# Masking the diagonal score blocks on TensorE ahead of the row maxima

## The diff under test

A constant, `masked`, is made at the start: for each of four heads a 128 x 128 triangle in BF16 with 0 where a score counts and -2^127 on and above the diagonal. For a diagonal unit TensorE first multiplies the identity with this constant into the PSUM bank (128 rows, 512 columns), and the four score products are added to it. VectorE then takes the maxima of this unit straight from PSUM as it does for the other units. ScalarE's copy, GpSimd's masking of the copy and VectorE's maxima of the copy go, with the tile `diag` and its semaphores; a bank of scores is now always released by VectorE. The tile `tops` gets a fourth column that stays 0, the value of a masked score.

```diff
@@ -61,6 +61,7 @@
 FP8_MAX = 448.0
 TWO_ONES = float(np.array([0x3F803F80], np.uint32).view(np.float32)[0])
 FINE = 16.0
+HIDE = -float(2.0 ** 127)
@@ -120,10 +121,7 @@
 AU = attend_units()
 NSU, NAU = len(SU), len(AU)
 assert NSU == NAU
-NSD = sum(u[0] for u in SU)
-NSR = NSU - NSD
 HALF1 = max(n for n, u in enumerate(SU) if u[1] >= 4) + 1
-HALF1_R = sum(not u[0] for u in SU[:HALF1])
 LOWER = min(n for n, u in enumerate(SU) if u[3] < 4)
 AHALF1 = sum(u[0] for u in AU)
 PV = [(1, kb) for kb in KEY_ORDER] + [(0, kb) for kb in range(4)]
@@ -138,11 +136,6 @@
 PV_AT = (7, 10, 15, 19, 22, 26, 28, 29, 35, 38, 40, 42)
 assert all(at > units[-1] for at, units in zip(PV_AT, PV_UNITS))
 
-DIAG_DONE = [n for n, u in enumerate(SU) if u[0]][1::2]
-MASK_DELAY = 0
-MASK_AFTER = {min(n + MASK_DELAY, (HALF1 if n < HALF1 else NSU) - 1): k for k, n in enumerate(DIAG_DONE)}
-DIAG_DELAY = 4
-DIAG_AFTER = {min(n + DIAG_DELAY, (HALF1 if n < HALF1 else NSU) - 1): k for k, n in enumerate(DIAG_DONE)}
@@ -321,7 +314,8 @@
         k_op = sb("k_op", [P, OPS, G, C], BF16)
         v_op = sb("v_op", [P, 2, CB, G, 32])
         probs = sb("probs", [P, RING, PT])
-        diag = sb("diag", [P, 2, 2, G, P])
+        masked = sb("masked_scores", [P, G, P], BF16)
+        mask_f = sb("mask_f", [P, P])
         ident = sb("ident", [P, P])
         identb = sb("identb", [P, P], BF16)
         wrep = sb("wrep", [P, 3 * HE])
@@ -368,7 +362,7 @@
         x_dq = sb("x_dq", [P, PT])
         z = sb("z", [P, PB, D])
         th = sb("th", [P, PB, D])
-        tops = sb("tops", [P, 2, 4, G, 3])
+        tops = sb("tops", [P, 2, 4, G, 4])
         top = sb("top", [P, 2, 4, G])
         e0 = sb("e0", [P, 2, 2, 4, G])
         top_n = sb("top_n", [P, 2, 4, G])
@@ -405,8 +399,8 @@
                 v_full v_done v_copied vt_full scanned carry_done suf_full suf_done
                 xs_done half_done fine_done pos_done neg_done far_done xq_done xdq_done
                 count_set ffn_full z_done th_done sig_done gate_done
-                upper_loaded0 upper_loaded1 upper_loaded2 lower_loaded0 lower_loaded1 lower_loaded2 s_full diag_copied diag_masked
-                diag_reduced s_reduced
+                upper_loaded0 upper_loaded1 upper_loaded2 lower_loaded0 lower_loaded1 lower_loaded2 s_full 
+                s_reduced
                 top_ready negated e0_ready hi_ready res_ready mid_ready low_ready rows_full rows_copied rows_loaded
                 v_op_zero v_op_ready st_full exp_done masked pv_done sums_copied sums_full scaled_done num_done
                 den_inverted o_done ot_full ot_copied y_full y1_done y2_done y3_done stored""".split():
@@ -639,16 +633,6 @@
                         act.wait_ge(S["gate_done"], p)
                     act.activation(th[:, :, :], z[:, :, :], ACT.Tanh, scale=0.5).then_inc(S["th_done"], 1)
 
-            def diag_copy(n, t):
-
-                k = sum(v[0] for v in SU[:n])
-                act.wait_ge(S["s_full"], NSU * t + n + 1)
-                if k >= 4 or later(t):
-                    act.wait_ge(S["diag_reduced"], 4 * t + k // 2 - 1)
-                act.activation(diag[:, k // 2 % 2, k % 2, :, :],
-                               s_ps[:, buffer(n, t, SBANKS, NSU), :].rearrange("p (h k) -> p h k", h=G), ACT.Copy)\
-                    .then_inc(S["diag_copied"], 1)
-
             def weights0(half, par, t):
 
                 act.wait_ge(S["top_ready"], 2 * t + (1 if half else 2))
@@ -686,8 +670,6 @@
             def do(what, u, par, of):
                 if what == "AU":
                     exps(of[0], 2 * u + par)
-                elif what == "SU" and SU[of[0]][0]:
-                    diag_copy(of[0], 2 * u + par)
                 elif what == "WEIGHT":
                     weights0(of[0], par, 2 * u + par)
                 elif what == "READ" and of[0] == "rows":
@@ -797,16 +779,18 @@
                     pe.wait_ge(S[f"lower_loaded{t % OPS}"], 32 * (t // OPS + 1))
                 before, m = slot_before(n, t, SBANKS, NSU)
                 if before >= 0:
-
-                    count = sum(v[0] == SU[m][0] for v in SU[:m]) + 1
-                    if SU[m][0]:
-                        pe.wait_ge(S["diag_copied"], NSD * before + count)
-                    else:
-                        pe.wait_ge(S["s_reduced"], NSR * before + count)
+                    pe.wait_ge(S["s_reduced"], NSU * before + m + 1)
+                bank = s_ps[:, buffer(n, t, SBANKS, NSU), :]
+                if is_diag:
+                    if n == 0 and t == 0:
+                        pe.wait_ge(S["pool_const"], 7)
+                    pe.matmul(bank, identb[:, :], masked[:, :, :].rearrange("p h k -> p (h k)"), start=True,
+                              stop=False, skip_group_check=True)
                 w = nk * P
                 for c, h in enumerate(heads):
-                    mm = pe.matmul(s_ps[:, buffer(n, t, SBANKS, NSU), c * w:(c + 1) * w], q_op[0:MROW, t % OPS, h, P * i:P * (i + 1)],
-                                   k_op[0:MROW, t % OPS, h, P * k0:P * (k0 + nk)], start=True, stop=True)
+                    mm = pe.matmul(bank[:, c * w:(c + 1) * w], q_op[0:MROW, t % OPS, h, P * i:P * (i + 1)],
+                                   k_op[0:MROW, t % OPS, h, P * k0:P * (k0 + nk)], start=not is_diag, stop=True,
+                                   skip_group_check=is_diag)
                 mm.then_inc(S["s_full"], 1)
 
             def attend(n, u, par):
@@ -1030,27 +1014,15 @@
 
                 is_diag, i, heads, k0, nk = SU[n]
                 half = i // 4
-                if is_diag:
-                    return
-                r = n - sum(v[0] for v in SU[:n])
                 dve.wait_ge(S["s_full"], NSU * t + n + 1)
-                slot = 0 if k0 == 0 else 1
+                slot = 2 if is_diag else 0 if k0 == 0 else 1
                 dve.tensor_reduce(tops[:, half, i % 4, heads[0]:heads[-1] + 1, slot],
                                   s_ps[:, buffer(n, t, SBANKS, NSU), 0:len(heads) * nk * P].rearrange("p (h k) -> p h k", h=len(heads)),
                                   AX.X, ALU.max).then_inc(S["s_reduced"], 1)
 
-            def reduce_diag(k, t):
-
-                half, i = (1, 0) if k < 2 else (0, 0)
-                i = 2 * (k % 2)
-                dve.wait_ge(S["diag_masked"], 4 * t + k + 1)
-                dve.tensor_reduce(tops[:, half, i:i + 2, :, 2],
-                                  diag[:, k % 2, :, :, :], AX.X, ALU.max).then_inc(S["diag_reduced"], 1)
-
             def maxima(half, t):
                 n = 2 * t + (1 if half else 2)
-                dve.wait_ge(S["s_reduced"], NSR * t + (HALF1_R if half else NSR))
-                dve.wait_ge(S["diag_reduced"], 4 * t + (2 if half else 4))
+                dve.wait_ge(S["s_reduced"], NSU * t + (HALF1 if half else NSU))
                 if later(t):
                     dve.wait_ge(S["e0_ready"], n - 2)
                     dve.wait_ge(S["low_ready"], n - 2)
@@ -1078,8 +1050,6 @@
             def do(what, u, par, of):
                 if what == "SU":
                     reduce(of[0], 2 * u + par)
-                    if of[0] in DIAG_AFTER:
-                        reduce_diag(DIAG_AFTER[of[0]], 2 * u + par)
                 elif what == "MAX":
                     maxima(of[0], 2 * u + par)
                 elif what == "READ" and of[0] == "out":
@@ -1110,6 +1080,13 @@
             pool.tensor_copy(identb[:, :], ident[:, :]).then_inc(S["pool_const"], 1)
             pool.iota(count_i[:, :], pattern=[[-P, CB]], base=C, channel_multiplier=-1)\
                 .then_inc(S["pool_const"], 1)
+            pool.memset(mask_f[:, :], 0.0).then_inc(S["pool_const"], 1)
+            pool.wait_ge(S["pool_const"], 5)
+            pool.affine_select(out=mask_f[:, :], in_=mask_f[:, :], compare_op=ALU.is_gt, fill=HIDE, base=0,
+                               pattern=[[-1, P]], channel_multiplier=1).then_inc(S["pool_const"], 1)
+            pool.wait_ge(S["pool_const"], 6)
+            pool.tensor_copy(masked[:, :, :], mask_f[:, :].rearrange("p (h k) -> p h k", h=1)
+                             .to_broadcast([P, G, P])).then_inc(S["pool_const"], 1)
 
             pool.wait_ge(S["wrep_loaded"], 16)
             for m in range(3):
@@ -1161,14 +1138,6 @@
             def finish(stage, p):
                 if not later_than_loop(p):
                     products(pool, stage, p)
-
-            def mask_diag(k, t):
-
-                wait_apart(pool, S["diag_copied"], NSD * t + 2 * k + 2)
-                tile = diag[:, k % 2, :, :, :].rearrange("p i h k -> p (i h) k")
-                pool.affine_select(out=tile, in_=tile, compare_op=ALU.is_gt, fill=0.0, base=0,
-                                   pattern=[[0, 2 * G], [-1, P]], channel_multiplier=1)\
-                    .then_inc(S["diag_masked"], 1)
 
             def max_parts(half, t):
@@ -1215,8 +1184,6 @@
             def do(what, u, par, of):
                 if what == "AU" and of[0] in MASKED:
```

(2 more changed lines are left out.)

## The program it belongs to

```python
def attention(x, Wqkv, bqkv, Wr, br):             # x: layer norm of the input, 4 x 1024 x 128
    b, c, d = x.shape                             # 4, 1024, 128
    h, he = (H, HE)                               # 16 heads of 8
    xh = x.reshape(b, c, h, he).transpose(0, 2, 1, 3)
    qkv = jnp.einsum('bhce,ef->bhcf', xh, Wqkv) + bqkv
    q, k, v = jnp.split(qkv, 3, axis=-1)
    att = jnp.einsum('bhqe,bhke->bhqk', q, k) / jnp.sqrt(jnp.float32(he))
    mask = jnp.tril(jnp.ones((c, c), dtype=att.dtype), k=-1)
    att = jax.nn.softmax(att * mask, axis=-1)     # a masked score counts as 0
    out = jnp.einsum('bhqk,bhke->bhqe', att, v)
    out = out.transpose(0, 2, 1, 3).reshape(b, c, d)
    return out @ Wr + br

y = x + attention(layernorm(x), ...) * silu(ffn(layernorm(x), ...))   # ffn: a 128 x 128 product in FP8 values
```

## Where the time went without the edit

| | |
|---|---|
| median of three runs | 605.45 us (605.35 to 605.76) |
| profiled execution: time, span | 602.22 us, 600.4 us |
| mean granted TensorE clock in it | 0.961 of full speed |
| TensorE (PE) busy | 520.6 us, 87% of the span |
| VectorE (DVE) busy | 487.8 us, 81% |
| ScalarE (ACT) busy | 456.1 us, 76% |
| GpSimd (POOL) busy | 338.1 us, 56% |
| chain of waits that ended last | PE 61%, DVE 13%, ACT 10%, issue 10%, POOL 3% |

### Profiler output for the unedited kernel

One profiled execution on the slowest core, in us unless ns is written; L12 is line 12 of the kernel. 1 busy time (PEld: TensorE's weight loads), 2 busy tenths in 40 slices (PEclk: granted clock), 3 DMA queues, 4 the chain that ended last, 5 costly groups with the idle time before them and its releaser, 6 DMA issues.

```text
span 600.4 us, 12822 instructions
## 1 busy us (share of the span) xinstructions
PE 520.6 (87%) x4003; PEld 243.0 (40%) x4065; DVE 487.8 (81%) x854; ACT 456.1 (76%) x953; POOL 338.1 (56%) x695
## 2 busy tenths in 40 slices
PE   0527699999999999989999899989999899999994
PEld 0224253544344434544354434444354434443332
DVE  6878988898889888979899788978889788878513
ACT  0414269888997989877987789878987788788881
POOL 6450548627773667464954677474954736473641
PEclk9957579999999999999999999999999999999999
DMA  5068114202240306011420316021420303020001
GB/s 141 8 197 249 43 40 157 82 2 81 92 149 3 81 22 211 10 49 51 159 82 2 97 41 199 2 59 42 159 82 2 98 2 82 2 59 2 2 19 37
DMA packets 50884, 43.51 MB, mean 72 GB/s; under 512 B 4864, under 2 KB 50816, under 8 KB 50816
## 3 DMA queue, kind: packets, MB, share of 16 engines
q1 hardware_dynamic: 47600, 42.36, 23.5%
q10 hardware_dynamic: 3216, 0.33, 0.4%
HBM read 21.31 MB, written 20.97 MB: 70 GB/s over the span
## 4 chain that ended last, share of the span: by engine, by line
PE 61%; DVE 13%; ACT 10%; issue 10%; POOL 3%; DMA 1%; another core or an unknown queue 0%; ACTq 0%; POOLq 0%; DVEq 0%
PE pv_ps L841 18%; PE st_ps L822 16%; PE s_ps L808 15%; ACT probs L672 5%; DVE tops L1038 5%; PE mix_ps L738 4%; PE mix_ps L787 3%; PE mix_ps L750 2%; DVE xn L941 2%; POOL probs L1211 1%; ACT diag L648 1%; ACT top_t L662 1%; DVE scaled L1069 1%; POOL diag L1169 1%; ACT sums_t L679 1%
## 5 line engine op out<-in xcount | busy, mean ns | idle before, releaser
L672 ACT ACTIVATE probs<-st_ps 128x512 f32<-128x512 f32 (+2 forms) x624 | 321.1, 568 | 75.6 <-PE st_ps L822 56.3
L1038 DVE TENSOR_REDUCE tops<-s_ps 128x1 f32<-128x512 f32 (+4 forms) x496 | 293.8, 632 | 49.4 <-PE s_ps L808 45.9
L808 PE MATMUL s_ps<-k_op,q_op 96*128 96x128 bf16 (+3 forms) x1152 | 232.3, 281 | 17.3 <-DVE tops L1038 9.1
L822 PE MATMUL st_ps<-q_op,k_op 128*128 128x512 bf16 (+3 forms) x706 | 203.5, 325 | 1.0 <-ACT probs L672 0.4
L1211 POOL TENSOR_SCALAR_AFFINE_SELECT probs<-probs 128x128 f32<-128x128 f32 (+2 forms) x368 | 124.1, 349 | 112.8 <-ACT probs L672 109.8
L841 PE MATMUL pv_ps<-probs,v_op 128*32 128x512 f32 (+3 forms) x1536 | 163.6, 498 | 4.2 <-ACT probs L672 3.7
L808 PEld LDWEIGHTS s_ps<-k_op,q_op 96*128 96x128 bf16 x1152 | 99.8, 99 | 60.9 <-DVE tops L1038 23.0
L822 PEld LDWEIGHTS st_ps<-q_op,k_op 128*128 128x128 bf16 x768 | 67.9, 97 | 139.6 <-ACT probs L672 106.2
L648 ACT ACTIVATE diag<-s_ps 128x512 f32<-128x512 f32 x128 | 76.7, 599 | 14.1 <-PE s_ps L808 14.1
L1169 POOL TENSOR_SCALAR_AFFINE_SELECT diag<-diag 128x1024 f32<-128x1024 f32 x64 | 70.2, 1097 | 30.2 <-ACT diag L648 30.1
L1047 DVE TENSOR_REDUCE tops<-diag 128x8 f32<-128x1024 f32 x64 | 77.4, 1210 | 9.5 <-POOL diag L1169 9.5
(11 more groups left out here) (114 smaller groups left out, 449.1 us busy)
## 6 DMA issues: line engine op xcount, KB each, us to landing
split_dram<-qk_p SPq DMA_DIRECT2D x36, 384.0 KB, 3.5
q_op<-split_dram SPq DMA_DIRECT2D x32, 288.0 KB
k_op<-split_dram SPq DMA_DIRECT2D x32, 288.0 KB
x_all<-L_attn_x SPq DMA_DIRECT2D x4, 512.0 KB, 8.4
out<-y SPq DMA_DIRECT2D x8, 256.0 KB, 4.3
split_dram<-qk_p SPq DMA_DIRECT2D x6, 288.0 KB, 4.3
split_dram<-probs SPq DMA_DIRECT2D x6, 288.0 KB, 3.9
split_dram<-qk_p SPq DMA_DIRECT2D x6, 96.0 KB, 3.8
```

The source lines that it names most:

```text
L672: act.activation(probs[:, buffer(n, t, RING, NAU), 0:w], st_ps[:, buffer(n, t, STBANKS, NAU), 0:w], ACT.Exp, scale=SCALE)\
L808: mm = pe.matmul(s_ps[:, buffer(n, t, SBANKS, NSU), c * w:(c + 1) * w], q_op[0:MROW, t % OPS, h, P * i:P * (i + 1)], k_op[0:MROW, t % OPS, ...
L822: mm = pe.matmul(st_ps[:, buffer(n, t, STBANKS, NAU), c * nq:(c + 1) * nq], k_op[:, t % OPS, h, P * kb:P * (kb + 1)], q_op[:, t % OPS, h, ...
L1038: dve.tensor_reduce(tops[:, half, i % 4, heads[0]:heads[-1] + 1, slot], s_ps[:, buffer(n, t, SBANKS, NSU), 0:len(heads) * nk * P].rearrang ...
```

## Forecast, written ahead of the run

The prediction took TensorE to bound the kernel: 605.45 us, plus 28 us for the added products, minus 4 us given back from TensorE's idle time, about 629.5 us, with a range of 615 to 638 us.

## On the chip

The edit cost 2.8% of the run time.

The kernel after takes 621.45 us (620.29 to 622.88, four runs) against 605.40 us of before: the ratio is 1.0278, with a 95% interval of 1.0254 to 1.0301, so it is 16 us slower. The mean granted TensorE clock is 0.955 in its profile, against 0.961. The spans of the two profiled executions are 620.6 and 600.4 us.

The account below looks back on a forecast made before the run.

Parts of the forecast that it names:

- The price of the product: On TensorE, 128 added products of 512 columns at 0.22 us spacing cost 1.7 us a step, 28 us in all.
- with no gap: TensorE's matmul starts follow one another without gaps, 0.23 us after 512 columns and 0.17 us after 384.
- The term for what is given back: TensorE's idle time, 3.5 us in 60, gives back 4 us as exponentials come sooner from a less loaded ScalarE.
- 10 us more of VectorE's work: On VectorE, 128 maxima (87.4 us) replace 64 (77.4 us); VectorE was held not to be the limit.
- The strongest way to the other side: TensorE's small spaces are hidden waits; lighter ScalarE closes them, products fill idle time, about 598 us; chance of faster 0.13.

## Looking back

### Why the direction was right and the parts of the sum were not

The prediction said that TensorE is the limit and that 128 added products (one for each of the 8 diagonal units of scores in each of 16 steps) make the kernel slower; it forecast 629.5 us within 615 to 638 us, and 621.45 us was measured.

**The main cause of the loss is the added product on TensorE.** Without the product the changed kernel takes 604.88 us, as much as the kernel before (ratio 1.0005, 0.9988 to 1.0021); with it, 621.45 us. With the product alone added, the kernel before goes to 615.55 us. All else that the change does, on three engines, comes to nothing in sum.

**The price of the product was right where it stands, and too high at the end.** The prediction took 0.22 us for each and 28 us for all. The trace of the kernel after has 0.22 us from start to start. On this the Trainium skill, page "TensorE: Matmul & The Clock Gate", section "Wait — 56ns, not 53.3ns?", states the columns over 2.4 GHz plus about 2.5 ns, 215.7 ns for 512 columns; the trace agrees. But only 16.6 us of the 28 reached the end, and 11 us where the product was added to the kernel before. The step that failed is "with no gap": the prediction read it from three matmul starts around the end of a lower half step (the scores for the lower four blocks of queries) and held it for the whole step. In the upper half it nearly holds for the kernel before, where three products cost 0.58 to 0.63 us; in the changed kernel they cost 0.43 us. In the lower half TensorE also waits for VectorE and ScalarE, by 0.1 to 0.4 us at a time in the stretch looked at, and there five products of 1.1 us cost the kernel before 0.20 to 0.63 us or nothing. In that stretch the changed kernel's TensorE needed 3.41 us without products and 3.29 us with two.

**Why the waits weren't seen.** The prediction took the idle time of TensorE, 3.5 us in 60, for what was left to win; about 1 us of it, by estimate, is matmuls whose records are missing. A modelled end reaches 0.16 us beyond the next start, so a wait shorter than that doesn't appear as idle time, and a longer one appears shortened. The stretch of 3.41 us shows one real wait of TensorE's matmuls, marked 0.27 us, while starts 0.28, 0.36 and 0.59 us apart stand where 384 columns need 0.17 us, 0.7 us in all. The Trainium skill, page "Perfetto Trace Analysis", section "Identifying the Most-Contended Engine", calls the share of matmul busy time a poor measure of how near TensorE is to its limit; this stretch agrees: TensorE is shown without work for 0.27 us of it, and two more products, 0.43 us, found room.

**The term for what is given back had the wrong source and a missing opposite.** The prediction gave back 4 us, for exponentials that come sooner from a lighter ScalarE. What the change gives back is VectorE's wait for GpSimd. Where GpSimd also multiplies and adds for the output, it came late with the mask of the diagonal copies; VectorE stood 2.06 us before it, held the PSUM banks of scores, and TensorE waited 1.07 us for a bank. With GpSimd's masking left out of the kernel before and ScalarE's copies kept, it took 591.02 us, 13.9 less. In the traces four such passages, 15.22 to 12.69 us for one, give 9.7 of the 11.8 us between the two profiled executions. In the change itself, without the product, the same passage takes 13.20 us.

**The change loses about as much again in VectorE's order.** The prediction counted 10 us more of VectorE's work and held it to be harmless, since VectorE isn't the limit. It didn't ask what now stands in front of what. The maxima of a diagonal unit now wait in VectorE's queue for TensorE's scores, and the reading of the value projection stands behind them: it starts 2.30 us after the projection's start, and TensorE waits 1.00 us for it, six times between 75 and 540 us. With this reading put one unit earlier it starts after 1.09 us, and the changed kernel takes 612.65 us, 8.8 less. The wait is 1.00 us without the product too, so it comes from the order and not from the product. Without the product the passage is 1.8 to 1.9 us longer than before, 11 us for the six of them; a second wait of TensorE for a bank, 0.72 us, can be most of what the reading leaves over, but it wasn't tried by itself.

**The sum.** The prediction had +28 for the product and −4 for the rest, +24. Measured are +16.6 and 0. The product was overrated by 11 us, the rest by 4 us the other way, which leaves the forecast 8 us too high. That the rest came to nothing is luck: VectorE's wait for GpSimd, which goes, and VectorE's new order, which costs, happen to be of a size, and the prediction priced neither. Making the product twice added another 17 us where a full price would have been 28 and where at least 22 was expected: in steady steps the second one cost 2.6 us for 16, of 3.5 us of spacing, so about a quarter of it still fell into waits.

**The strongest way to the other side** had said that the small spaces are waits and the products fill them, with 598 us as the end. It was right about a part of the spaces, 11 us of 28 in the changed kernel. In the upper half of a step most of the price was paid, and the lighter ScalarE didn't lower the time: with its copies gone and no product the kernel took 604.88 us, as before.

### What to carry to other kernels

Price an added matmul by its spacing from start to start, but ask in each part of a step whether the starts are as even as the columns; a wait shorter than the matmul's drawn tail is not shown as idle time. Work taken from engines off the limit paid here only where one of them held the limiting engine up, so look for the passages in which one of them does other work at the same time. When an operation moves to another engine's queue, look at what now stands behind it in that queue: moving one reading by one unit was worth 8.8 us, half of what the 128 products cost.

### What was not expected of the hardware

A second product right behind the first, with the same weights and into the same bank, takes the same 0.21 us (0.43 us for two), and adding four products of 128 columns onto a bank takes 0.22 us as writing them did. The product keeps its spacing in every trace (median 0.216 us to the next start, with it added to the kernel before, in the changed kernel and made twice), so that 128 of them cost 11, 17 and again 17 us in three places is not for a cheaper product; most of the difference to 28 us fell into waits of TensorE.
